# Grouping the slot products of a bucketed edge sum by chunk, with thresholds 128 columns wide

## What was changed

The four slot products of a chunk are issued in one run, in each chunk's fourth batch and ahead of its move, and the rank products follow them (they stood in the second batch). The ring of masks stays at eight. The mask, its product and its output have 128 columns or rows instead of 120.

```diff
-                act.activation(reach[:, r, 0:SLOTS], block_no[:, 0:SLOTS], ACT.Sign, bias=border[:, bass.ds(g, 1)])\
+                act.activation(reach[:, r, :], block_no[:, :], ACT.Sign, bias=border[:, bass.ds(g, 1)])\
                    .then_inc(reach_made, 1)
...
-            def goto(i, k):
-                c, s, b = i * XS + k // CB, k // CB % 2, k % CB
-                if b == 0:
-                    wait(pe, index_ready, c - 1)
-                pe.wait_ge(reach_made, i * BODY + (k + 1))
-                pe.matmul(ps[0:SLOTS, GOTO + s, b:b + 1], reach[:, k % RS, 0:SLOTS],
-                          goto16[:, bass.ds(i * BODY + k, 1)], start=True, stop=True).then_inc(reach_used, 1)
+            def gotos(i, s):
+
+                c, nb = i * XS + s, CB if not isinstance(i, int) else chunk_batches(i * XS + s)
+                wait(pe, index_ready, c - 1)
+                pe.wait_ge(reach_made, c * CB + nb)
+                for b in range(nb):
+                    pe.matmul(ps[:, GOTO + s % 2, b:b + 1], reach[:, (s * CB + b) % RS, :],
+                              goto16[:, bass.ds(c * CB + b, 1)], start=True, stop=True).then_inc(reach_used, 1)
...
-            for k in range(RS):
-                goto(0, k)
+            for c in range(RS // CB):
+                gotos(0, c)
...
-                if k % CB == 1 and (not last or k // CB + 2 < CHUNKS):
+                if k % CB == CB - 1 and (not last or k // CB + RS // CB < CHUNKS):
+                    gotos(i, k // CB + RS // CB)
                     rank(i, k // CB + 2)
                 if not is_direct(k):
                     move(i, k)
-                if not last or k + RS < NBAT:
-                    goto(i, k + RS)
```

## The program it belongs to

```python
edge_aggr = jnp.zeros((n, 128)).at[src].add(edge_attr)          # n = 6250
combined = jnp.concatenate([x, edge_aggr, global_expand], axis=-1) @ W_c + b_c
h = softplus(combined @ W1 + b1)
h = softplus(h @ W2 + b2)
x = layernorm(x + h @ W3 + b3)
```

## Baseline

| what | value |
|---|---|
| time, median of three runs | 1773.62 us |
| the profiled execution: its own time / its span | 1769.65 us / 1768.0 us |
| busy share of the span: PE, DVE, ACT, POOL | 96%, 76%, 61%, 67% |
| chain of waits that ended last | PE 82%, DMA 6% (`arena<-in_feats`, the loads of edge rows, 3%), issue 3%, DVE 2%, POOL 2% |
| 400 to 700 us: PE, DVE, POOL busy of 300 us; granted clock | 296.62, 220.96, 232.02; 1.00 |
| 700 to 1000 us: the same | 300.00, 225.86, 232.61; 1.00 |
| 100 to 400 us: the same, and POOL instructions | 283.75, 203.79, 215.70 (210 instructions); 0.97 |
| fp16 weight loads at 400 to 1200 us, mean: 128x120 (`reach`), 128x128 (`tri`, L1186) | 131 ns, 97 ns |
| gap before each indirect DMA of GpSimd, 700 to 726 us | 0.30 us (one of 20: 0.31 us) |

### One profiled run, no edit

The page is one execution under the profiler, slowest core; times in us unless marked ns, Lnnn a source line. Parts: engine busy times, 40 slices in busy tenths (PEclk is TensorE's granted clock), DMA queues, the critical chain, the costliest instruction groups (busy, mean ns, idle before and its releaser), DMA issues.

```text
span 1768.0 us, 61009 instructions
## 1 busy us (share of the span) xinstructions
PE 1695.3 (96%) x14853; PEld 1619.0 (92%) x14853; DVE 1343.2 (76%) x3881; ACT 1073.2 (61%) x3479; POOL 1190.3 (67%) x1482
## 2 busy tenths in 40 slices
PE   7898999999999999999999999999899999999985
PEld 4788899999999999999999999999899999999953
DVE  7774677777767777777777777777589998898966
ACT  1444455555555555555555555555488888888886
POOL 1565677777777777777777777777655555555535
PEclk9898999999999999999999999999999999999998
DMA  6488777887776677776766667777699999999922
GB/s 160 114 279 283 270 241 246 261 264 249 249 236 209 218 222 223 221 218 208 222 215 211 209 214 223 223 222 217 183 297 298 300 299 302 295 301 299 298 87 60
DMA packets 166151, 413.21 MB, mean 234 GB/s; under 512 B 28533, under 2 KB 43813, under 8 KB 163896
## 3 DMA queue, kind: packets, MB, share of 16 engines
q1 hardware_dynamic: 103824, 234.69, 43.8%
q0 software_dynamic: 54608, 174.58, 29.7%
q10 hardware_dynamic: 7689, 3.60, 1.2%
HBM read 234.52 MB, written 178.23 MB: 233 GB/s over the span
## 4 chain that ended last, share of the span: by engine, by line
PE 82%; DMA 6%; issue 3%; DVE 2%; POOL 2%; ACT 1%; POOLq 1%; ACTq 0%; SPq 0%; DVEq 0%
PE ps L1228 53%; PE ps L1300 22%; DMA arena<-in_feats 3%; PE ps L1199 2%; PE ps L1186 2%; DMA buckets<-arena,index 2%; POOL buckets L522 1%; PE ps L1190 1%; DVE arena L875 1%; PE ps L1335 1%; DMA buckets<-arena,direct_at 1%; PE ps L1196 0%; DVE xn L885 0%; POOL sums L564 0%; DVE stats L891 0%
## 5 line engine op out<-in xcount | busy, mean ns | idle before, releaser
L1228 PE MATMUL ps<-arena 128*120 128x129 f32 x9084 | 1110.9, 279 | 3.9 <-DVE arena L803 3.2
L1228 PEld LDWEIGHTS ps<-arena 128*120 128x120 f32 x9084 | 1061.7, 184 | 4.8 <-DVE arena L803 3.7
L522 POOL DMA_INDIRECT buckets<-arena,index x757 | 796.4, 1052 | 255.8 <-issue 185.2
L803 DVE TENSOR_SCALAR arena<-slot_no,slot_f 128x360 f32<-128x360 f16 x1514 | 573.0, 426 | 294.5 <-PE ps L1228 272.9
L1013 ACT ACTIVATE arena<-ps 120x387 f32<-120x387 f32 x757 | 373.9, 494 | 448.4 <-PE ps L1228 411.5
L1300 PE MATMUL ps<-mark,members 128*128 128x128 f32 x3648 | 412.5, 276 | 8.5 <-ACT mark L1114 5.9
L1300 PEld LDWEIGHTS ps<-mark,members 128*128 128x128 f32 x3648 | 410.1, 192 | 10.8 <-issue 10.3
L847 DVE TENSOR_SCALAR mark<-node_no,members 128x128 f32<-128x128 f16 x1368 | 362.3, 332 | 55.5 <-DMA members<-buckets 47.6
L564 POOL TENSOR_TENSOR sums<-sums,staged 128x128 f32 x456 | 225.5, 495 | 197.8 <-ACT staged L1102 121.1
L968 ACT ACTIVATE reach<-block_no,arena 128x120 f16<-128x120 f16 x806 | 310.2, 386 | 0.7 <-PE ps L1238 0.7
L1108 ACT ACTIVATE apart<-node_no,members 128x128 f32<-128x128 f16 x456 | 181.2, 397 | 35.8 <-DMA members<-buckets 27.7
(11 more groups left out here) (169 smaller groups left out, 618.9 us busy)
## 6 DMA issues: line engine op xcount, KB each, us to landing
members<-buckets SPq DMA_DIRECT2D x456, 258.0 KB, 3.6
arena<-in_feats SPq DMA_DIRECT2D x201, 516.0 KB, 4.7
buckets<-arena,index POOLq DMA_INDIRECT x757
xn<-in_x ACTq DMA_DIRECT2D x1, 2800.0 KB
arena<-in_xT SPq DMA_DIRECT2D x11, 250.0 KB, 4.2
out_rows<-xn SPq DMA_DIRECT2D x11, 224.0 KB
buckets<-arena,direct_at POOLq DMA_INDIRECT x98, 2.4
arena<-in_src SPq DMA_DIRECT2D x1, 805.5 KB
```

Source lines behind the costliest of these rows:

```text
L522: pool.indirect_dma_start(units, bass.IndirectOffsetOnAxis(ap=index[0:SLOTS, s, b:b + 1], axis=0), rows[0:SLOTS, o, :], None).then_inc(sca ...
L803: dve.tensor_scalar(perm[0:TP, b, t, :], slot_no[0:TP, :, :].rearrange("p r b -> p (r b)"), slot_f[0:TP, s, b * TPB + t:b * TPB + t + 1], ...
L1228: mm = pe.matmul(ps[0:SLOTS, MOVED + b, r * ROWF:(r + 1) * ROWF], perm[0:TP, b, t, r * SLOTS:(r + 1) * SLOTS], feat[0:TP, s, b * TPB + t, ...
```

## Expected

TensorE was taken to set the middle stage's pace, with GpSimd as second limit. Some 10 us of 850 plus 8 us from 100 to 400 us make 18 us off 1773.6: 1755 us, range 1736 to 1769 us.

## Measured

The edit saved 0.56% of the run time.

The kernel takes 1763.97 us after the change (median of four runs, 1761.51 to 1765.46) against 1773.69 us before in the same comparison: a ratio of 0.9944, with a 95% interval of 0.9933 to 0.9956. It is 9.7 us faster. The profiled execution of the kernel after took 1765.21 us, its span is 1763.4 us.

The account below looks back on a forecast made before the run.

Parts of the forecast that it names:

- 10 us from 400 to 1250 us: Later middle stage: TensorE can gain about 1.2%, some 10 us of 850, before row buffers fill and GpSimd sets the pace.
- 8 us from 100 to 400 us: Early middle stage: GpSimd has more room (279 of 300 us), but edge-row loads end part of the waits; 8 us counted.
- TensorE's saving: TensorE, middle stage: four slot products in a run cost 0.26 instead of 0.44 us; 36 us over 202 chunks, up to 50.
- The cap by GpSimd: GpSimd, 400 to 1200 us: 582 indirect DMAs busy 615.8 us plus 0.30 us issue time each, 790 of 800 us.
- One argument for that cap: GpSimd, 400 to 1200 us: 615.8 us busy and 178.9 us of gaps before the DMAs, together 795 of 800 us.
- The stall behind the masks: Slot-product run waits for ScalarE's fourth mask; 0.1 us a chunk beyond the saving gives about 1794 us; unlikely, slower 0.06.

## Looking back

### Why the prediction was right, and where it was not

The main cause of the measured outcome: grouping four slot products and giving them 128 columns saves TensorE 0.23 us a chunk, and GpSimd, which issues one scatter behind the other without idle time, lets only part of it through. With GpSimd relieved of one DMA a body (the direct batch handled like the others, in the kernels before and after alike), the same change was worth 36.9 us (1798.3 to 1761.4 us); in the real kernel it was worth 9.7 us. A memset of 0.54 us more a body on GpSimd made the kernel after 25 us slower. The forecast was 18 us less, 10 us from 400 to 1250 us and 8 us from 100 to 400 us; the time lies in its range, but one of the two terms failed and the other came out by luck in its size.

**TensorE's saving was priced rightly in size, less so in its parts.** The prediction took 0.11 us for a product alone and 0.05 us for each one right behind it, so 0.18 us a chunk and a little more for the wider mask. Without the direct batches, where TensorE alone sets the pace, grouping at 120 columns saved (24.33 - 23.76) / 4 = 0.14 us a chunk and the 128 columns another 0.09 us, so the wider mask was no small matter. In a run of loads the next one follows after 0.05 us instead of 0.07 us. The Trainium skill (TensorE: Matmul & The Clock Gate, section on weight-path perf modes) says that weights of another type than fp32 are loaded in a faster way when there are 128 of them. The traces agree: a load between two batches of moves took 131 ns with 120 columns and 96 ns with 128. They add that this alone saved nothing (1798.6 against 1798.3 us) while a load stood by itself between fp32 passes.

**The cap by GpSimd was right; that its size came out in the second half of the middle stage was luck.** The prediction gave 10 us from 400 to 1250 us, or 1.2%, as what GpSimd had left: 800 us less 615.8 us for 582 indirect DMAs and a gap of 0.30 us before each. It left out the DMAs that zero a piece of the buckets in the same stretch (400 to 1200 us, kernel before):

```profile
L507 POOL DMA_INDIRECT buckets<-sums,fill_now x5 | 5.0, 998 | 1.5 <-issue 1.2 <-ACT arena L1013 0.3
```

With them the sum is 620.8 + 587 x 0.30 = 796.9 us, and only 3 us were left, 0.4%. A body fell by 1.3% all the same, from 23.26 to 22.96 us, 9.1 us over 30 bodies, because the DMAs took less time: 541.9 us for 511 of them before, 533.4 us after, with the gaps at 0.31 us in both. That their length would give way was no part of the prediction, and no run shows why it did. TensorE by itself could have gone to 22.4 us, as some bodies of the trace show (22.37 us between runs of slot products at 703.48 and 725.85 us).

**One argument for that cap was empty.** Busy time and idle time before every instruction of GpSimd were added up to 795 of 800 us and taken as a sign that it is full. On any engine these two make up the whole stretch; here the five DMAs left out are the rest. What did carry the point is that the gap was 0.30 us whether or not something was waited for: in the kernel before, with GpSimd relieved of one DMA a body, most gaps were 0.43 to 0.79 us. Even so the length of a DMA on GpSimd is no constant: on average 1.06 and 1.05 us in the kernels before and after, 1.01 and 1.03 us in the same two with GpSimd relieved. Only the added memset proved that GpSimd's time is on the path.

**The 8 us from 100 to 400 us did not come.** This is the step that failed. Room for GpSimd was read there from an average (279 of 300 us) over two different parts. In bodies 1 to 4 the chain of waits holds 12 to 13 us in each body for a load of edge rows that must wait for the direct scatter to land; TensorE's pace is nothing to it, and the period went from 29.1 to 30.0 us. In the kernel before, with the direct batch handled like the others, it was 25 to 27 us. In bodies 5 to 17 GpSimd issues 18 DMAs a body, since each body also zeroes a piece of the buckets, instead of the 17 of later bodies, and the period is 24.2 us before and after. The room in the average was the idle time of bodies 1 to 4: in the kernel before, GpSimd's gaps beyond 0.30 us sum to 21 us there and to under 2 us in bodies 5 to 17.

**The stall behind the masks, named as the strongest way to the slower side, was a wait that cost little.** TensorE waited 32.3 us for masks from 100 to 1200 us, against 15.8 us before. With every mask made four batches earlier these waits were gone, others for the copied rows and the permutations took their place, and the time was 1769 us, not lower. In bodies 1 to 4 it was a cost: they took 29.0 us with the masks earlier and 30.0 us without, some 4 us in all, but bodies 18 to 48 then took 23.13 us instead of 22.96 us (one trace each). Listed waits also say too little of a stall: a run of four products that came late took 0.56 us instead of 0.24 us (kernel after, at 627.50 us).

What stays open: what stretches single DMAs of GpSimd from 1.00 to 1.1 or 1.5 us, and why less so after the change; and how bodies 5 to 17 divide between GpSimd's issue and the landing of its scatters, since there the memset showed only 0.25 us a body, against 0.61 us in bodies 18 to 48.

### What to carry to other kernels

Before pricing a saving on the busiest engine, take for each other engine the smallest gap that it keeps even behind an instruction that waited for nothing, add it to the busy time, and do so for each part of a stage on its own: GpSimd at 77% busy was full. Take the sum as a sign and not as a price, since the length of an instruction can change: by it 0.4% was left, and a body became 1.3% shorter. What settled it was work added on the engine in question. If a wait on the changed instruction appears, ask what its releaser waited for before mending it. To learn what a change is worth by itself, shift a little work off the next limit in both kernels and compare again: here 9.7 us became 36.9 us.

### What was not expected of the hardware

Eight more columns made a weight load shorter (131 to 96 ns), and in a run of such loads the pitch fell from 0.07 to 0.05 us; the same load alone between fp32 passes gained nothing. Giving TensorE one batch more of moves per body, so as to take one DMA from GpSimd, left the kernel after no slower: 1761.4 us against 1764.0 us, in separate comparisons. And GpSimd's indirect DMAs became shorter in the kernel after, 541.9 to 533.4 us for 511 of them, though nothing in them was changed.
